# Graph network, last stage: the accumulator is transposed and its quadrants added on VectorE, and the normalization runs in seven chunks

## The edit

`quarter_sum` is gone. TensorE transposes each 128 x 128 block of `acc` into PSUM, in pieces of four blocks (the last piece of a chunk has two) over four banks; VectorE adds the four quadrants of a piece with a `tensor_reduce` over the quadrant index. The 98 node tiles are handled in CH = 7 chunks of 14. For each chunk GpSimd adds x1, subtracts the mean and multiplies by the reciprocal root; ScalarE squares and takes the root; VectorE forms the two sums, scales them and takes the reciprocal. The steps of different chunks are interleaved in each engine's program, each engine working up to three chunks behind the quadrant sums, and each chunk has its own store.

```diff
--- before.py
+++ after.py
@@ -172,7 +172,6 @@
 
 
         acc = outer.enter_context(nc.sbuf_tensor("acc1", [P, ACC], F32))
-        quarter_sum = outer.enter_context(nc.sbuf_tensor("quarter_sum", [P, F], F32))
         edge_layer(nc, maker, NB, NT, ACC, local, first_i, iota_n, ident, minus_p, acc, table1,
                    parts_d, local_d, idx, hid_d, direction_d, weight, w2, parts_s)
 
@@ -181,38 +180,72 @@
             y = sb("y6", [P, NN, F])
             x1 = sb("x1_again", [P, NN, F])
             sq = sb("sq6", [P, NN, F])
-            stat = sb("stat6", [P, 2, NN])
-            p_n = [ps("p_m0"), ps("p_m1")]
-            quarters_made = sem("quarters_made")
-            sums6_mm, sums6_copied, d6, want6, got6, y_made, y_stored, x1_back = (
-                sem("sums6_mm"), sem("sums6_copied"), sem("d6"), sem("want6"), sem("got6"), sem("y_made"), sem("y_stored"),
-                sem("x1_back"))
+            stat = sb("stat6", [P, 4, NN])
+            p_q = [ps(f"p_q{n}") for n in range(4)]
+            CH = NN // NG
+            PIECES = [(n, min(4, NG - n)) for n in range(0, NG, 4)]
+            NP = len(PIECES)
+            x1_back, turned, joined, with_x, mean_made, centred, squared, var_made, rooted, inverted, y_made, y_stored, d6 = (
+                sem("x1_back"), sem("turned"), sem("joined"), sem("with_x"), sem("mean_made"), sem("centred"), sem("squared"),
+                sem("var_made"), sem("rooted"), sem("inverted"), sem("y_made"), sem("y_stored"), sem("d6"))
+
+            def chunk(tile, c):
+
+                return tile[:, c * NG:(c + 1) * NG]
+
+            def per_node(row, c):
+
+                return stat[:, row, c * NG:(c + 1) * NG]
+
+            def spread(row, c):
+
+                return per_node(row, c).unsqueeze(2).to_broadcast([P, NG, F])
 
             block = st.enter_context(nc.Block())
 
             @block.sync
             def _(sp):
                 sp.dma_start(x1[:].rearrange("p n f -> p (n f)"), rows_d).then_inc(x1_back, 16)
-                sp.wait_ge(y_made, 1)
-                sp.dma_start(out, y[:].rearrange("p n f -> p (n f)")).then_inc(y_stored, 16)
-                sp.wait_ge(y_stored, 16)
+                for c in range(CH):
+                    sp.wait_ge(y_made, c + 1)
+                    sp.dma_start(out[:, c * NG * F:(c + 1) * NG * F], chunk(y, c).rearrange("p n f -> p (n f)")).then_inc(y_stored, 16)
+                sp.wait_ge(y_stored, 16 * CH)
 
             @block.tensor
             def _(pe):
-                pe.wait_ge(quarters_made, 3)
-                for g in range(NN // NG):
-                    if g >= 2:
-                        pe.wait_ge(sums6_copied, g - 1)
-                    for j in range(NG):
-                        n = g * NG + j
-                        mm = pe.matmul(p_n[g % 2][:, j * F:(j + 1) * F], acc[:, n * P:(n + 1) * P], quarter_sum[:],
-                                       start=True, stop=True)
-                    mm.then_inc(sums6_mm, 1)
+                for c in range(CH):
+                    for g, (first, count) in enumerate(PIECES):
+                        k = c * NP + g
+                        if k >= 4:
+                            pe.wait_ge(joined, k - 3)
+                        for j in range(count):
+                            n = c * NG + first + j
+                            mm = pe.transpose(p_q[k % 4][:, j * P:(j + 1) * P], acc[:, n * P:(n + 1) * P], ident[:])
+                        mm.then_inc(turned, 1)
+
+            @block.gpsimd
+            def _(pool):
+                pool.wait_ge(x1_back, 16)
+                for s in range(CH + 3):
+                    if s < CH:
+                        pool.wait_ge(joined, NP * (s + 1))
+                        pool.tensor_tensor(chunk(y, s), chunk(y, s), chunk(x1, s), ALU.add).then_inc(with_x, 1)
+                    if 0 <= s - 1 < CH:
+                        pool.wait_ge(mean_made, s)
+                        pool.tensor_tensor(chunk(y, s - 1), chunk(y, s - 1), spread(0, s - 1), ALU.subtract).then_inc(centred, 1)
+                    if 0 <= s - 3 < CH:
+                        pool.wait_ge(inverted, s - 2)
+                        pool.tensor_tensor(chunk(y, s - 3), chunk(y, s - 3), spread(3, s - 3), ALU.mult).then_inc(y_made, 1)
 
             @block.scalar
             def _(act):
-                act.wait_ge(want6, 1)
-                act.activation(stat[:, 0], stat[:, 1], ACT.Sqrt).then_inc(got6, 1)
+                for s in range(CH + 2):
+                    if 0 <= s - 1 < CH:
+                        act.wait_ge(centred, s)
+                        act.activation(chunk(sq, s - 1), chunk(y, s - 1), ACT.Square).then_inc(squared, 1)
+                    if 0 <= s - 2 < CH:
+                        act.wait_ge(var_made, s - 1)
+                        act.activation(per_node(2, s - 2), per_node(1, s - 2), ACT.Sqrt).then_inc(rooted, 1)
 
             @block.vector
             def _(dve):
@@ -224,21 +257,24 @@
                     ins.then_inc(d6, 1)
                     dve.wait_ge(d6, done[0])
 
-                dve.tensor_tensor(quarter_sum[:], ident[:, 0:F], ident[:, F:2 * F], ALU.add).then_inc(quarters_made, 1)
-                for q in (2, 3):
-                    dve.wait_ge(quarters_made, q - 1)
-                    dve.tensor_tensor(quarter_sum[:], quarter_sum[:], ident[:, q * F:(q + 1) * F], ALU.add
-                                      ).then_inc(quarters_made, 1)
-                dve.wait_ge(x1_back, 16)
-                for g in range(NN // NG):
-                    dve.wait_ge(sums6_mm, g + 1)
-                    dve.tensor_tensor(y[:, g * NG:(g + 1) * NG].rearrange("p n f -> p (n f)"),
-                                      p_n[g % 2][:, 0:NG * F],
-                                      x1[:, g * NG:(g + 1) * NG].rearrange("p n f -> p (n f)"), ALU.add
-                                      ).then_inc(sums6_copied, 1)
-                dve.wait_ge(sums6_copied, NN // NG)
-                layernorm(then, dve, got6, want6, y[:], stat, sq[:])
-                dve.sem_inc(y_made, 1)
+                for s in range(CH + 3):
+                    if s < CH:
+                        for g, (first, count) in enumerate(PIECES):
+                            n, k = s * NG + first, s * NP + g
+                            dve.wait_ge(turned, k + 1)
+                            dve.tensor_reduce(y[:, n:n + count], p_q[k % 4][:, 0:count * P].rearrange("p (n q f) -> p n f q", q=4, f=F),
+                                              AX_X, ALU.add).then_inc(joined, 1)
+                    if 0 <= s - 1 < CH:
+                        dve.wait_ge(with_x, s)
+                        then(dve.tensor_reduce(per_node(0, s - 1), chunk(y, s - 1), AX_X, ALU.add))
+                        dve.tensor_scalar(per_node(0, s - 1), per_node(0, s - 1), 1.0 / F, None, ALU.mult).then_inc(mean_made, 1)
+                    if 0 <= s - 2 < CH:
+                        dve.wait_ge(squared, s - 1)
+                        then(dve.tensor_reduce(per_node(1, s - 2), chunk(sq, s - 2), AX_X, ALU.add))
+                        dve.tensor_scalar(per_node(1, s - 2), per_node(1, s - 2), 1.0 / F, EPS, ALU.mult, ALU.add).then_inc(var_made, 1)
+                    if 0 <= s - 3 < CH:
+                        dve.wait_ge(rooted, s - 2)
+                        dve.reciprocal(per_node(3, s - 3), per_node(2, s - 3)).then_inc(inverted, 1)
 
 
 def attention_layer(nc, maker, NN, NT, ACC, xT, w, wT, att, bias, idx, dst_ext, src_flat, emb, vec, fc1, parts,
```

## The program it belongs to

```python
x = layernorm(x + attention_layer(x, edge_index, W, att_src, att_dst, bias))
x = layernorm(x + edge_layer(x, src, dst, edge_attr_3, edge_attr_10, edge_weight, weights))
# edge_layer ends in: segment_sum(edge_out, edge_dst, num_segments=12500)
# layernorm(x) = (x - mean) / sqrt(var + 1e-5), over the 32 features of a node
```

## Where the time went without the edit

| what | before |
|---|---|
| median of 3 runs | 5900.29 us |
| the profiled execution's own time | 5904.57 us |
| its span | 5902.8 us |
| edge layer's last accumulation ends | about 5834.3 us |
| last stage: first operation to end of span | 5834.8 to 5902.8 us, 68.0 us |
| granted TensorE clock from 5835.5 to 5902.8 | 0.50 (1.2 GHz) |
| VectorE busy from 5877.5 to 5902.8 | 18.93 of 25.30 us |

### One profiled run, no edit

How to read it: one execution, slowest core, us unless ns; L and a number is a source line. 1 busy time by engine, 2 the same in 40 slices (tenths; PEclk the granted TensorE clock), 3 DMA queues, 4 the chain that set the end, 5 groups by cost and what they waited for, 6 DMA issues and landing times. The chain is left out here.

```text
span 5902.8 us, 131170 instructions
## 1 busy us (share of the span) xinstructions
PE 4160.3 (70%) x29794; PEld 3329.6 (56%) x29794; DVE 4722.2 (80%) x10718; ACT 2486.0 (42%) x7406; POOL 4038.2 (68%) x4166
## 2 busy tenths in 40 slices
PE   3233344443444333499999999999999999999997
PEld 2122222222222222387777778777778778778776
DVE  3255566655555557699999999999999999999995
ACT  0000011100000000266666666666666666666663
POOL 4777777777777760477777777777777777777771
PEclk9966666666666666799999999999999999999997
DMA  4222222222222220888888888888888888888882
GB/s 101 45 59 59 64 63 64 58 59 58 59 58 59 56 52 12 188 172 175 173 173 174 174 176 173 174 175 173 173 175 176 173 176 174 173 174 176 175 175 63
DMA packets 629209, 739.44 MB, mean 125 GB/s; under 512 B 383640, under 2 KB 526744, under 8 KB 626808
## 3 DMA queue, kind: packets, MB, share of 16 engines
q0 software_dynamic: 166400, 384.48, 36.9%
q1 hardware_dynamic: 462376, 351.18, 21.2%
HBM read 313.88 MB, written 94.20 MB: 69 GB/s over the span
## 5 line engine op out<-in xcount | busy, mean ns | idle before, releaser
L976 POOL DMA_INDIRECT source<-table,idx_b x1664 | 1722.7, 1035 | 705.9 <-issue 487.3
L458 POOL DMA_INDIRECT rows<-table,idx_c x1664 | 1610.5, 968 | 574.5 <-issue 506.8
L1085 PE MATMUL p_sumb<-prodb,ident 128*128 128x192 f32 x6656 | 1234.7, 328 | 1.1 <-DVE prodb L1288 1.1
L1070 PE MATMUL p_w<-prod,ident 128*128 128x192 f32 x6656 | 1208.8, 330 | 20.4 <-DMA prod<-prod 19.1
L528 PE MATMUL win<-hot,rows 128*35 128x128 f32 x3328 | 651.5, 375 | 755.5 <-DVE hot L764 735.5
L1070 PEld LDWEIGHTS p_w<-prod,ident 128*128 128x128 f32 x6656 | 1096.5, 190 | 120.9 <-DMA prod<-prod 56.0
L1085 PEld LDWEIGHTS p_sumb<-prodb,ident 128*128 128x128 f32 x6656 | 1099.7, 189 | 65.7 <-DVE prodb L1288 1.7
L528 PEld LDWEIGHTS win<-hot,rows 128*35 128x35 f32 x3328 | 500.3, 158 | 975.7 <-issue 615.1
L1048 PE MATMUL p_w<-w_part,hid 96*128 96x512 bf16 (+1 forms) x3328 | 913.5, 356 | 181.8 <-DVE prod L1309 91.5
L776 DVE TENSOR_TENSOR acc<-acc,win 35x128 f32 x1664 | 465.0, 279 | 468.2 <-issue 257.6
L1303 DVE TENSOR_TENSOR prod<-p_w,v 128x768 f32<-128x768 f32 x832 | 789.7, 949 | 6.0 <-PE p_w L1070 6.0
(11 more groups left out here) (172 smaller groups left out, 4058.2 us busy)
## 6 DMA issues: line engine op xcount, KB each, us to landing
prod<-prod POOLq DMA_DIRECT2D x416, 768.0 KB
dst_row<-local_d SPq DMA_DIRECT2D x208, 512.0 KB
hid<-hid_d SPq DMA_DIRECT2D x208, 384.0 KB
hid_d<-high SPq DMA_DIRECT2D x312, 128.0 KB
nodes<-parts_d SPq DMA_DIRECT2D x1664, 24.0 KB
rows<-table,idx_c POOLq DMA_INDIRECT x1664, 2.5
hid_d<-middle SPq DMA_DIRECT2D x208, 128.0 KB
source<-table,idx_b POOLq DMA_INDIRECT x1664
```

What stands on the lines that cost most here:

```text
L458: pool.indirect_dma_start(rows[:, s, t], None, table, bass.IndirectOffsetOnAxis(ap=idx_c[:, s, t:t + 1], axis=0)).then_inc(rows_landed[s][ ...
L976: pool.indirect_dma_start(source[:, b, t], None, table1, bass.IndirectOffsetOnAxis(ap=idx_b[:, b, t:t + 1], axis=0)).then_inc(source_lande ...
L1070: mm = pe.matmul(p_suma[:, h * HT * OA:(h + 1) * HT * OA], ident[:], prod[:, h, u], start=(u == 0), stop=(u == 7))
L1085: mm = pe.matmul(p_sumb[:, h * HT * OB:(h + 1) * HT * OB], ident[:], prodb[:, h, :, u, 0:OB], start=(u == 0), stop=(u == 7))
```

## Expected

Bound: an unoverlapped chain of 42.03 us matmuls, about 19.5 us normalization, then the store. Forecast: 25 us to the last sum, 1.5 x1 wait, 7 dependent steps, 2.5 store: 36 against 68; with 3 added, 29 less: 5871 us, range 5863 to 5884.

## On the chip

The edit hardly moved the run time (-0.41%).

| | before | after |
|---|---|---|
| median | 5899.9 us (6 runs, 5897.22 to 5902.77) | 5874.92 us (6 runs, 5871.59 to 5880.56) |
| ratio | | 0.9959, 95% interval 0.9949 to 0.9969 |
| span of the profiled execution | 5902.8 us | 5873.3 us |
| its last stage, from the issue of the x1 load to the end | 5834.8 to 5902.8, 68.0 us | 5833.6 to 5873.3, 39.7 us |
| VectorE busy in the stage | 23.25 us | 31.31 us |

The kernel is 25.0 us faster (0.41%). The stage itself is 28.3 us shorter. The changed kernel in stretches shows who works when. The columns are the stretch, its length, busy time and instructions of TensorE, its weight loads, VectorE, ScalarE and GpSimd, then the granted TensorE clock, the DMA share and GB/s.

What follows compares the result with a forecast made beforehand.

Steps and rivals of the forecast that it cites:

- TensorE's turning: Last stage, transposes of the accumulator: about 0.23 us each, 98 in 23 us, 3.3 us a chunk against 6.0 before.
- VectorE's chunk: Last stage, VectorE's work per chunk: 4.0 us for quadrant sums, reductions and small operations, setting the pace.
- the three small operations: VectorE's small operations in each chunk: 0.5 us, scaled from L84 and L91 of the kernel before.
- 3 us for semaphore hops and for engines slowing each other: Allowance added to the 36 us last stage: 3 us, making the saving 29 us instead of 32.
- The last quadrant sum: End of VectorE's seventh chunk of quadrant sums: about 25 us after the stage's start at 5834.8.
- The wait for x1: Head of the last stage: the x1 load holds back the first GpSimd addition by about 1.5 us.
- GpSimd's three passes: GpSimd's work per chunk in the last stage: 3.3 us, at 0.93 us for 384 elements.
- ScalarE's two: ScalarE's work per chunk: about 1 us at VectorE's pace, or 3.5 if its table changes twice a chunk.
- The dependent steps behind the last sum: End of the last stage: chunk seven's dependent steps after its last quadrant sum take 7 us.
- The last store: End of the kernel: the store of one seventh takes about 2.5 us.
- The feared slowdown to 9 us a chunk: Chunk loop: GpSimd and VectorE slow each other, ScalarE's table changes enter; about 5906 us, no separate chance given.
- The stage as forecast: The whole last stage: 36 us instead of 68, before 3 us added for hops and engines slowing each other.

## Afterwards

### Why the prediction was right, and which term of it was off

It forecast 5871 us with a range of 5863 to 5884. Measured were 5874.9 us, 25.0 us (0.41%) below the kernel before. The main cause, shown by undoing either half: the last stage fell from 68.0 to 39.7 us, because TensorE's part became short (17.3 us busy for 98 transposes instead of 42.0 for 98 matmuls) and because the normalization runs beside it. With the matmul put back and the chunks kept the stage took 53.3 us (ratio 0.9975), with the turn kept and the normalization in whole-array passes 44.7 us (ratio 0.9966). The gains overlap: 14.7 and 23.3 us alone, 28.3 together.

Why they don't add up: with the matmuls, VectorE was idle 3.4 us of each 6 us chunk, and its normalization was hidden. With the turn VectorE is the bottleneck. Against the turn alone, the chunks take four passes of 3.4 us (13.7 us) off VectorE and bring back 7.9 us in small operations per chunk (9.1 us for seven chunks against 1.2 for the whole array). VectorE's busy time falls from 36.9 to 31.3 us, and the stage by 5.0.

Point by point:

- TensorE's turning, forecast at 3.3 us a chunk: the first pieces of four took 0.85 us each, 3.0 us for 14, at a granted clock of 0.50 (1.2 GHz). The clock then went to 1.00 (2.4 GHz), and a chunk took 2.1 us. It was back at 0.50 from 5850 to 5855.5, and the chunk turned there took 3.3 us, still less than VectorE's 4.5. The forecast that VectorE would set the pace was right.
- VectorE's chunk, forecast at 4.0 us: measured 4.50. This is the term that was mis-sized. Quadrant sums (forecast 2.3, measured 2.06) and reductions (forecast 1.3, measured 1.07) came in cheaper, and the three small operations, two tensor_scalar and a reciprocal, took 1.31 instead of 0.5. The forecast had this only as a lump, "3 us for semaphore hops and for engines slowing each other", tied to no row. The sum without it was 36 us and the stage took 39.7: that 3 us came close was luck.
- What lengthened the small operations was GpSimd. The two tensor_scalar of a chunk, on 14 elements in SBUF, took 0.68 and 0.49 us beside a running GpSimd operation and ended within 0.04 us of its end. With GpSimd idle one took 0.17 us. With their operands in PSUM and GpSimd running, both took 0.17 us, a chunk took 3.69, and the stage was 4.1 us shorter.
- By the rule of the Trainium skill, "SBUF — State Buffer", section "Who interferes with whom", a tensor_scalar in a two-port mode and a GpSimd operation exclude each other for a whole instruction, while a tensor_reduce on this chip does not take part. Its "VectorE: DVE Perf Modes", section "Mode 2×_2P — use both read ports for one tensor", excludes PSUM operands from that mode. The times just given agree with both.
- The last quadrant sum, forecast 25 us after the stage's start, or 26.5 with the wait for x1, came after 29.4. The four chunks from 5842.9 to 5860.9 took 18.0 us instead of 16. Most of the rest lies at the head, where VectorE added the quadrants of two chunks at TensorE's pace (6.9 us) before it began on the first chunk's mean.
- The wait for x1 was forecast to hold back GpSimd's first addition by 1.5 us. It held it back by 3.2, as the load took 7.0 us and not the 5.6 of the store it was likened to. VectorE had other work meanwhile: it idled 1.38 us, and a kernel that leaves out the wait and the addition of x1 had a stage 1.1 us shorter. So the term was right for what it cost the stage, and wrong for what was held back.
- GpSimd's three passes, forecast at 3.3 us a chunk, took 3.0, and ScalarE's two, forecast at 1, took 0.8. Neither set the pace.
- The dependent steps behind the last sum, forecast at 7 us: measured 7.1. The last store, forecast at 2.5 us: measured 3.3.
- The feared slowdown to 9 us a chunk did not come. ScalarE loaded a table once in the stage, for 1.28 us, off the path: its squares needed no load of their own.
- The stage as forecast, with the lump added, was 39 us; it was 39.7. The time fell 3.3 us less than the stage, which no term of the forecast allowed for. With an unused tile of 128 bytes per partition kept, so that the edge layer's tiles lie as before, the changed kernel took 5871.9 us and gained as much as its stage did. The kernel before, with that tile made only in the last stage, had a ratio of 1.0006 (0.9997 to 1.0015). The same holds for the other kernels: without the tile, the turn alone and the sums in PSUM gained 4.3 and 3.6 us less than their stages did; with it, the chunks alone gained 0.7 less. That speaks for a cost of placement of 3 to 4 us in the edge layer, but what became slower there is not shown.

### What to carry to other kernels

Overlap and a cheaper bottleneck are not two gains to add: once the bottleneck is cheap, the engine that was hidden behind it sets the pace, so price its chunk operation by operation. When GpSimd takes work from VectorE, look at what small tensor_scalar operations on VectorE run beside it, and put their operand in PSUM if they are held. A long transfer at the head of the chain of waits is worth only the idle time behind it: here 1.1 of 7.0 us.

### What the runs showed of the hardware

- A VectorE tensor_scalar of 14 fp32 elements with its operand in SBUF took up to 0.68 us beside a GpSimd tensor_tensor, ending within 0.04 us of it, and 0.17 us with GpSimd idle or with the operand in PSUM. VectorE reductions were not lengthened beside GpSimd: 0.60 us against 0.62 from SBUF with GpSimd idle, and 2.06 us for the four quadrant sums of a chunk against 2.05 in the kernel where GpSimd does nothing.
- The fp32 matmuls by `quarter_sum` kept TensorE busy for 42 us at a granted clock of 0.50 throughout, in the kernel before and in the one with the chunks alone. With transposes in the same place the clock rose to 1.00: in the changed kernel they began at 5833.6 and the stretch from 5838 to 5840 has a mean of 0.68, the next 1.00. The Trainium skill, "TensorE: Matmul & The Clock Gate", section "Part 4: PE-mode transpose", says that the full clock does not engage in transpose mode; here it did, and the trace decides.
- At the clock of 0.50 an fp32 transpose of 128x128 took 0.21 us (0.85 us for four), and an fp32 matmul with 128 weight columns and 32 moving ones 0.43 us (42.03 us for 98).
